# All quarters' fields turned and written out at once, loads and head in another order, two of six pair chunks in three f32r passes

### What does this kernel compute?

```python
e = jnp.stack([tbl_0[ids[:, 0]], ..., tbl_38[ids[:, 38]]], axis=1)     # (2048, 39, 16)
def _cin_layer(x0, xk, W, b):
    out = jnp.einsum('bhd,bmd,shm->bsd', xk, x0, W) + b[None, :, None]
    return jax.nn.relu(out)
x1 = _cin_layer(e, e, W1, b1)        # 128 outputs from 39 x 39 pairs
x2 = _cin_layer(e, x1, W2, b2)       # 128 outputs from 128 x 39 pairs
z = jnp.concatenate([x1.sum(axis=-1), x2.sum(axis=-1)], axis=-1)
h = jnp.concatenate([z, dense_ctx], axis=1)
h = jnp.maximum(h @ W_top1 + b_top1, 0.0)
h = jnp.maximum(h @ W_top2 + b_top2, 0.0)
y = h @ W_top3
```

### What does the change do?

The fields of a tile are turned in five transposes of 128 x 128 blocks of the flat (field, dimension) axis instead of four transposes per quarter, copied out of PSUM in two ScalarE activations, and written to DRAM once per tile, followed by 17 wrapped fields. The rest is spread from DRAM too, in four loads instead of eight. A chunk is now one of two shifts of the first factor (`one`) by one of three of the second (`other`), so a quarter loads two `one` and three `other` blocks of 117 rows instead of one and six. Chunks 4 and 5 get a high part (ScalarE) and a low part (VectorE), and their matmul becomes three f32r passes; their places in `USE_AT` move back. In the head, the weights' high part goes from VectorE to ScalarE, the loads of quarter 0's rest are issued by ScalarE, and the copies of the rest of quarter 1 come behind the spreading of quarter 2.

```diff
-CHUNKS = SHIFTS // CHUNK_SHIFTS
+ONES, OTHERS = 2, 3
+CHUNKS = ONES * OTHERS
+SPLIT = (4, 5)
...
 USE_AT = {(3, 0): (2, 0), (3, 5): (2, 1), (3, 8): (2, 2), (0, 2): (1, 3),
-          (0, 5): (1, 4), (0, 9): (1, 5), (1, 2): (1, CHUNKS)}
-REST_AT = {(0, 9): (2, 0)}
+          (1, 0): (1, 4), (1, 2): (1, 5), (1, 4): (1, CHUNKS)}
+HIGH_AT = {(0, 2): (1, 4), (0, 5): (1, 5)}
+LOW_AT = {(0, 6): (1, 4), (0, 9): (1, 5)}
+REST_AT = {(1, 1): (2, 0)}
...
-X1_AT = (1, 4)
+X1_AT = (1, 5)
...
 # SyncE, head and tile
+            write_fields(0, first=True)
             for quarter in range(AHEAD):
-                if quarter == 2:
-                    copy_rest(1)
-                spread_fields(0, quarter)
+                spread_fields(0, quarter, nth=quarter)
+            copy_rest(1)
...
                 for q in range(QUARTERS):
+                    ahead = q + AHEAD
+                    if ahead < QUARTERS:
+                        spread_fields(t, ahead)
+                    elif ahead > QUARTERS and not last:
+                        spread_fields(t + 1, ahead - QUARTERS)
                     if not (last and q + 2 >= QUARTERS):
                         copy_rest(t * QUARTERS + (q + 2))
-                    if not (last and q + AHEAD >= QUARTERS):
-                        spread_fields(t + (q + AHEAD) // QUARTERS, (q + AHEAD) % QUARTERS)
+                    if ahead == QUARTERS and not last:
+                        wait_spread_read(t)
+                        write_fields(t + 1)
+                        spread_fields(t + 1, 0)
...
 # SyncE, spread_fields (the new order of its loads)
+                if nth != 0:
+                    spread_rest(sp, q)
+                spread_one(0)
+                sp.dma_start(other[SHIFTED:P, p, 0:EXTRA_OTHERS, :],
+                             from_dram(q, other_first(0, CHUNK_SHIFTS), [row, EXTRA], [ONES * row, EXTRA_OTHERS])
+                             ).then_inc(extra_spread[p], 16)
+                spread_other(0)
+                spread_one(1)
+                spread_other(1)
+                spread_other(2)
...
 # ScalarE
+            def keep_fields_t(t, first=False):
...
+                nc.scalar.activation(fields_t[:, 0:whole, :].rearrange("p k b -> p (k b)"), turned[:, 0, :], ACT.Copy)
+                nc.scalar.activation(fields_t[0:LAST_ROWS, whole, :], turned[0:LAST_ROWS, 1, 0:P],
                                      ACT.Copy).then_inc(fields_t_kept, 1)
+            def make_pairs_high(c, quarter):
+                act.wait_ge(pairs_made, quarter * CHUNKS + (c + 1))
...
+                nc.scalar.activation(pairs_high[0:n, SPLIT.index(c), :], pairs[0:n, c, :],
+                                     ACT.Copy).then_inc(pairs_high_made, 1)
...
 # VectorE
-                nc.vector.tensor_copy(fields[:, 0:FIELDS, :], rows[:]).then_inc(fields_copied, 1)
-                nc.vector.tensor_copy(fields[:, FIELDS:XFIELDS, :], rows[:, 0:XFIELDS - FIELDS, :]).then_inc(fields_copied, 1)
+                nc.vector.tensor_copy(fields[:], rows[:]).then_inc(fields_copied, 1)
...
+            def make_pairs_low(c, quarter):
+                s, n = SPLIT.index(c), chunk_size(c)
+                dve.wait_ge(pairs_high_made, quarter * NS + (s + 1))
+                nc.vector.tensor_tensor(out=pairs_low[0:n, s, :], in0=pairs[0:n, c, :],
+                                        in1=pairs_high[0:n, s, :].bitcast(f32),
+                                        op=ALU.subtract).then_inc(pairs_low_made, 1)
...
 # TensorE
-                for d in range(QDIMS):
-                    last_one = nc.tensor.transpose(turned[0:XFIELDS, q % 2, P * d:P * (d + 1)],
-                                                   fields[:, :, QDIMS * q + d], ident[:])
+                for b in range(BLOCKS_T):
+                    n = min(P, FLAT - P * b)
+                    at = P * (b % QDIMS)
+                    last_one = nc.tensor.transpose(turned[0:n, b // QDIMS, at:at + P], flat[:, P * b:P * b + n], ident[:])
...
+                if c in SPLIT:
+                    s = SPLIT.index(c)
+                    pe.wait_ge(pairs_low_made, quarter * NS + (s + 1))
+                    low = pairs_low[0:k, s, :]
+                    nc.tensor.matmul(x1_sum[:], w1_high[0:k, s, :], pairs_high[0:k, s, :], start=(c == 0), stop=False)
+                    nc.tensor.matmul(x1_sum[:], w1_low[0:k, s, :], pairs_high[0:k, s, :], start=False, stop=False)
+                    nc.tensor.matmul(x1_sum[:], w1_high[0:k, s, :], low, start=False, stop=False).then_inc(pairs_used, 1)
+                    return
```

More of the change, by code:

```diff
@@ L28 @@
 SHIFTS = FIELDS // 2 + 1
+ONES, OTHERS = 2, 3
+CHUNKS = ONES * OTHERS
 CHUNK_SHIFTS = 3
-CHUNKS = SHIFTS // CHUNK_SHIFTS
+SPLIT = (4, 5)
+NS = len(SPLIT)
 SHIFTED = CHUNK_SHIFTS * FIELDS
 EXTRA = P - SHIFTED
+EXTRA_OTHERS = 2
 K18, K19 = SHIFTS - 2, SHIFTS - 1
[L34 to L40, removed]
+REST_FIRST = [(EXTRA, FIELDS - K18 - EXTRA), (FIELDS - K18 + EXTRA, K18 - EXTRA + 1)]
+REST_RUNS = [(2, 2, EXTRA + 1, (EXTRA + 1 + K18) % FIELDS, FIELDS - K18 - EXTRA - 1),
+             (1, 2, EXTRA, EXTRA + K19, FIELDS - K19 - EXTRA + 1),
+             (2 * (FIELDS - K18 - EXTRA), 2, FIELDS - K18 + EXTRA, EXTRA, K18 - EXTRA + 1),
+             (2 * (FIELDS - K18 - EXTRA) + 1, 2, FIELDS - K18 + EXTRA, EXTRA + 1, K18 - EXTRA)]
+REST_PAIRS = 2 * sum(n for _, n in REST_FIRST)
 REST = REST_PAIRS + 1
 REST_ROWS = 3 * REST
-XFIELDS = 66
+WRAPPED = ONES * OTHERS * CHUNK_SHIFTS - 1
+SPREAD_ROWS = FIELDS + WRAPPED
+FLAT = FIELDS * DIM
+BLOCKS_T = -(-FLAT // P)
+LAST_ROWS = FLAT - P * (BLOCKS_T - 1)
+OUT_DMAS = 4
 GROUP = 4
@@ L118, in chunk_at, with one_first, other_first @@
     return {**two_ahead, **first_places}.get(here)
+def one_first(i):
+    return ONES - 1 - i
+def other_first(j, shift):
+    return 1 + CHUNKS * shift + ONES * j
 def chunk_runs(c):
-    runs = [(i, CHUNK_SHIFTS, 0, CHUNK_SHIFTS * c + i, FIELDS) for i in range(CHUNK_SHIFTS)]
-    if c < len(EXTRA_PARTNERS):
-        runs.append((SHIFTED, 1, 0, EXTRA_PARTNERS[c], EXTRA))
+    i, j = c % ONES, c // ONES
+    runs = [(u, CHUNK_SHIFTS, one_first(i), other_first(j, u), FIELDS) for u in range(CHUNK_SHIFTS)]
+    if j < EXTRA_OTHERS:
+        runs.append((SHIFTED, 1, one_first(i), other_first(j, CHUNK_SHIFTS), EXTRA))
     return runs
@@ L155, in dlrm_tower @@
         rows = sb("rows", [P, FIELDS, DIM])
-        fields = sb("fields", [P, XFIELDS, DIM])
+        fields = sb("fields", [P, FIELDS, DIM])
         act_fields = sb("act_fields", [P, FIELDS, DIM])
         dve_fields = sb("dve_fields", [P, FIELDS, DIM])
-        fields_t = sb("fields_t", [XFIELDS, 2, QCOLS])
-        one = sb("one", [P, 2, QCOLS], f32r)[:].bitcast(f32)
-        other = sb("other", [P, 2, CHUNKS, QCOLS], f32r)[:].bitcast(f32)
+        fields_t = sb("fields_t", [P, BLOCKS_T, P])
+        one = sb("one", [P, 2, ONES, QCOLS], f32r)[:].bitcast(f32)
+        other = sb("other", [P, 2, OTHERS, QCOLS], f32r)[:].bitcast(f32)
+        dense3 = sb("dense3", [3 * DENSE, BATCH], f32r)
         rest_one = sb("rest_one", [REST, 2, QCOLS])
@@ L164, in dlrm_tower @@
         pairs = sb("pairs", [P, CHUNKS, QCOLS])
+        pairs_high = sb("pairs_high", [P, NS, QCOLS], f32r)
+        pairs_low = sb("pairs_low", [P, NS, QCOLS], f32r)
+        w1_high = sb("w1_high", [P, NS, S1], f32r)
+        w1_low = sb("w1_low", [P, NS, S1], f32r)
         rest_pairs = sb("rest_pairs", [REST, QCOLS])
@@ L206, in dlrm_tower @@
         p1_low = top_parts[:, before_last:2 * before_last]
-        dense_parts = top_parts[0:3 * DENSE, 2 * before_last:2 * before_last + BATCH]
+        dense_parts = dense3[:]
         wt1_dense_parts = rest[0:3 * DENSE, :]
         wt1_whole = wt1_sb[:].rearrange("p c n -> p (c n)")
-        wt1_high = one.rearrange("p a n -> p (a n)").bitcast(f32r)
-        wt1_low = top_parts[:, 2 * before_last + BATCH:2 * before_last + BATCH + 2 * H1]
+        one_parts = one.rearrange("p a i n -> p (a i n)").bitcast(f32r)
+        wt1_high = one_parts[:, 0:2 * H1]
+        wt1_low = one_parts[:, 2 * H1:4 * H1]
         wt2_whole = wt2_sb[:].rearrange("p c n -> p (c n)")
@@ L250, in dlrm_tower @@
         fields_t_kept = sem("fields_t_kept")
-        fields_out = [sem(f"fields_out_{p}") for p in range(2)]
-        one_spread = [sem(f"one_spread_{p}") for p in range(2)]
-        other_spread = [[sem(f"other_spread_{p}_{c}") for c in range(CHUNKS)] for p in range(2)]
+        fields_out = sem("fields_out")
+        spread_begun = sem("spread_begun")
+        spread_read = sem("spread_read")
+        one_spread = [[sem(f"one_spread_{p}_{i}") for i in range(ONES)] for p in range(2)]
+        other_spread = [[sem(f"other_spread_{p}_{j}") for j in range(OTHERS)] for p in range(2)]
+        extra_spread = [sem(f"extra_spread_{p}") for p in range(2)]
         rest_spread = [sem(f"rest_spread_{p}") for p in range(2)]
         pairs_made = sem("pairs_made")
+        pairs_high_made = sem("pairs_high_made")
```

(112 more changed lines are left out.)

63 lines of the change are left out of this document (34 added, 29 removed).

### Where does the old version spend its time?

One profiled execution on the slowest core, in us unless ns is written; L12 is line 12 of the kernel. 1 busy time (PEld: TensorE's weight loads), 2 busy tenths in 40 slices (PEclk: granted clock), 3 DMA queues, 4 the chain that ended last, 5 costly groups with the idle time before them and its releaser, 6 DMA issues.

```text
span 2313.3 us, 44294 instructions
## 1 busy us (share of the span) xinstructions
PE 2191.7 (95%) x9008; PEld 1657.4 (72%) x9008; DVE 1933.3 (84%) x5304; ACT 1785.2 (77%) x6415; POOL 1293.9 (56%) x1185
## 2 busy tenths in 40 slices
PE   0679999999999999999999999999999999999999
PEld 0457777777777777777777777777777777777765
DVE  1368889898898988888898889889888988988882
ACT  0368788788887888888788878878887888888884
POOL 7545655565665656566565656556555655654120
PEclk9999999999999999999999999999999999999989
DMA  3479889888998988899889888988898898888770
GB/s 90 103 171 191 185 181 193 188 182 184 194 190 179 192 189 184 180 196 191 180 185 192 189 177 189 195 187 181 190 191 181 185 195 188 184 183 188 160 129 1
DMA packets 179174, 405.44 MB, mean 175 GB/s; under 512 B 34653, under 2 KB 78601, under 8 KB 178105
## 3 DMA queue, kind: packets, MB, share of 16 engines
q0 software_dynamic: 94528, 257.06, 61.2%
q1 hardware_dynamic: 84374, 146.58, 22.0%
q10 hardware_dynamic: 84, 0.14, 0.0%
HBM read 124.88 MB, written 8.66 MB: 58 GB/s over the span
## 4 chain that ended last, share of the span: by engine, by line
PE 73%; DVE 8%; DMA 7%; issue 5%; POOL 4%; SPq 1%; ACT 1%; DVEq 1%; POOLq 0%; ACTq 0%
PE parts L939 19%; PE parts L941 19%; PE parts L940 19%; PE x_sum L903 13%; DVE lanes L823 3%; DMA rows<-tbl,idx 3%; POOL rows L404 3%; DMA lanes<-lanes 2%; DVE pairs L660 1%; ACT scaled L565 1%; DMA other<-spread_from 1%; PE turned L887 1%; PE parts L970 1%; DVE folded L719 1%; DVE rest_low L679 1%
## 5 line engine op out<-in xcount | busy, mean ns | idle before, releaser
L939 PE MATMUL parts<-w_high,x_high 128*128 128x512 f32 (+1 forms) x2560 | 1151.9, 450 | 23.5 <-DVE lanes L823 21.9
L823 DVE SCALAR_TENSOR_TENSOR lanes<-parts,dve_fields,lanes 128x128 f32<-128x128 f32 x3328 | 951.0, 342 | 163.3 <-PE parts L941 160.3
L565 ACT ACTIVATE lanes<-parts,act_fields 128x128 f32<-128x128 f32 x3072 | 876.7, 401 | 272.1 <-PE parts L941 223.0
L941 PE MATMUL parts<-w_high,x_low 128*128 128x512 f32 (+1 forms) x2560 | 991.0, 387 | 0.0
L940 PE MATMUL parts<-w_low,x_high 128*128 128x512 f32 (+1 forms) x2560 | 990.1, 387 | 0.0
L565 ACT ACTIVATE scaled<-parts,act_fields 128x128 f32<-128x128 f32 x3072 | 841.2, 416 | 125.6 <-PE parts L941 125.5
L404 POOL DMA_INDIRECT rows<-tbl,idx x650 | 804.9, 1238 | 198.2 <-issue 196.3
L939 PEld LDWEIGHTS parts<-w_high,x_high 128*128 128x128 f32 x2560 | 482.5, 188 | 213.9 <-issue 60.1
L432 POOL DMA_DIRECT2D lanes<-scaled x256 | 250.0, 977 | 660.3 <-ACT scaled L565 600.2
L940 PEld LDWEIGHTS parts<-w_low,x_high 128*128 128x128 f32 x2560 | 483.2, 189 | 170.8 <-issue 89.7
L941 PEld LDWEIGHTS parts<-w_high,x_low 128*128 128x128 f32 x2560 | 481.5, 188 | 96.7
(11 more groups left out here) (101 smaller groups left out, 669.6 us busy)
## 6 DMA issues: line engine op xcount, KB each, us to landing
lanes<-scaled POOLq DMA_DIRECT2D x256, 768.0 KB, 7.1
other<-spread_from SPq DMA_DIRECT2D x384, 234.0 KB
lanes<-lanes POOLq DMA_DIRECT2D x256, 192.0 KB, 8.6
one<-spread_from SPq DMA_DIRECT2D x64, 234.0 KB
rows<-tbl,idx POOLq DMA_INDIRECT x650
spread_from<-fields_t SPq DMA_DIRECT2D x64, 132.0 KB
other<-spread_from SPq DMA_DIRECT2D x64, 88.0 KB
rest<-rest SPq DMA_DIRECT2D x63, 70.0 KB
```

The lines of the kernel that those rows point to most:

```text
L565: last_one = nc.scalar.activation(into, parts[:, g % BANKS, S2 * j:S2 * (j + 1)], ACT.Copy, scale=act_fields[:, m, i:i + 1])
L823: nc.vector.scalar_tensor_tensor(out=into, in0=part, scalar=scale, in1=into if made else b2_rows[:], op0=ALU.mult, op1=ALU.add).then_inc(t ...
L939: nc.tensor.matmul(into, high, w2_high[:, w], start=True, stop=False)
L941: nc.tensor.matmul(into, low, w2_high[:, w], start=False, stop=True).then_inc(parts_made, 1)
```

### What were the times without the change?

| what | value |
|---|---|
| median of 3 runs | 2307.98 us |
| the profiled execution's own time / its span | 2315.33 us / 2313.3 us |
| TensorE busy (PE) | 2191.7 us, 95% |
| VectorE busy (DVE) | 1933.3 us, 84% |
| ScalarE busy (ACT) | 1785.2 us, 77% |
| GpSimd busy (POOL) | 1293.9 us, 56% |
| granted TensorE clock, mean | 0.993 |
| L903 matmuls of pairs into x_sum, busy | 396.8 us in 768 records (two for each of 384 f32 matmuls) |
| L887 transposes, busy | 40.0 us in 256 |

### Did it help?

The kernel now needs 3.2% more time.

The changed kernel takes 2383.27 us (median of 4 runs, 2374.6 to 2388.94) against 2309.82 us before, ratio 1.0316 with a 95% interval of 1.0275 to 1.0358. The forecast was 2270 us, between 2250 and 2295.

The account below looks back on a forecast made before the run. TensorE was taken to set the pace in the steady tiles, as long as VectorE gives banks back in time. 2308 - 22 - 19 - 12 + 15 = 2270 us, 8 times in 10 between 2250 and 2295 us.

Parts of the forecast that it names:

- Three f32r passes in place of one f32 matmul for two chunks: TensorE, steady tiles: three f32r passes take 0.69 us against 0.86 us, for two chunks in each of 64 quarters; gains 22 us.
- Fewer transposes: TensorE's stream: 256 transposes of 0.11 us each become 80, gaining 19 us.
- An earlier head: Head: TensorE's 10.4 us wait for VectorE's lanes goes, 10 us, plus 2 us from the earlier first quarter.
- VectorE frees banks late: VectorE subtracts twice more a quarter, 1.3 us; with five banks its backlog sometimes reaches TensorE, an estimated 15 us lost.
- strongest way to slower: VectorE becomes pacer, or ScalarE holds banks: 86 us plus about 5 us against 53 gained, 2346 us; slower by over 0.3%: 0.07.
- the gains forecast, 53 us: Whole kernel: gains of 22 us from pair chunks, 19 us from transposes and 12 us from the head.

### Why was the prediction wrong?

**The main cause, which the prediction lacked.** It looked at what the change does to matmuls, transposes and large loads, and took the rest's two small copies (SBUF to SBUF, once a quarter) as unchanged. They went from 35 to 37 rows. With 37 rows the copy in the head landed 13.45 us after its issue, with 35 rows 4.45 us. Padding the rest to 40 rows, and nothing else, took the changed kernel from 2383.27 to 2236.55 us, so this one number of rows costs 147 us, twice the whole loss of 73. Put alone into the kernel before, 37 rows took it only from 2310 to 2333 us: most of the 147 us arises only together with the rest of the change, above all with the once-a-tile write and the loads that wait for it, as the next paragraph shows. The packets show the reason. With 37 rows the 74 packets of the head's two copies ran one at a time, from 70.74 to 82.37 us; with 40 rows up to 9 ran at once and all 80 were done within 2 us; with 35 rows up to 8 ran at once. The Trainium skill, "DMA: Bandwidth & Descriptors", section "Why a DMA increments its semaphore by 16 and not by 1", says that a DMA uses the largest number of engines up to 16 that divides its slowest dimension on both sides, and by that rule it is one for 37 rows. The trace agrees.

**How it reached TensorE.** In two ways. The copies came late for the rest's own matmul, 17.1 us of waits between 300 and 2150 us, and the writes and loads issued behind the copies came late too: the once-a-tile write to DRAM took 16.5 us from its issue to the first load behind it, where it took 8.4 with 40 rows, VectorE stopped for the rest's loads (76.0 us in that part), and TensorE stopped for VectorE (68.2 us). After a stop of 6.15 us its passes were 0.43 us apart instead of 0.23, at a granted clock of 1.2 GHz. The Trainium skill, "TensorE: Matmul & The Clock Gate", section "Part 1: The HAM clock gate", describes such a fall after idling, and the trace agrees. With 37 rows kept, removing either way alone gave little: 34 us with loads that wait for no write, 25 us with the copies issued ahead of the loads, 99 us with both.

**Three f32r passes in place of one f32 matmul for two chunks, 22 us: right.** One f32 matmul holds TensorE 0.86 us and three f32r passes 0.69 us, as forecast. Putting the two chunks back into f32 cost 18 us in the changed kernel and 26 us in the version whose loads waited for no write.

**Fewer transposes, 19 us: right in price.** Each still takes 0.11 us and 176 are gone. No run took them alone.

**An earlier head, 12 us: too small, and hidden.** The forecast was that TensorE's early waits for VectorE's lanes would go, and they did: between 57 and 300 us they fell from 12.6 to 2.2 us. But 10.7 us of waits for the late copies stand there now, against 3.9. In the changed kernel the end of the first tile (the p_t reduction) came at 218.3 us instead of 225.9, a gain of 7.6 us. In the padded one it came at 196.8, 29 us earlier. The step missed that the gathers end earlier: the first fields are copied at 53.17 us instead of 59.95, because the weights' cast (w_high) moved off VectorE and their subtraction (w_low) behind that copy: two gathers that had taken 3.38 and 5.08 us beside them now take 0.94 us each.

**VectorE frees banks late, 15 us lost: wrong, it was none.** Its added subtractions cost 0.68 us each, as priced, but in the padded kernel TensorE waits 6.5 us for lanes between 300 and 2150 us against 8.2 us before, with VectorE 89% busy. VectorE still waits 102.9 us for parts there. The prediction's strongest way to slower, VectorE as the pacer at 2346 us, was not the one that came: putting the two chunks back into f32, which takes the 128 subtractions away, made the changed kernel slower.

**The sum, once the row count is right.** By the spans, the padded kernel gains 2313.3 - 2234.8 = 78.5 us: 29.1 up to the first tile's p_t reduction, 47.6 from there to the last tile's (1999.4 us become 1951.8) and 1.8 after it. Of the 47.6, fifteen sixteenths of the 22 and 19 us are 38, and TensorE's waits between 300 and 2150 us are 12 us shorter (11.0 against 22.8). So the gains forecast, 53 us, were all there and more. Even without the fault of the rows the forecast of 2270 us would have been 33 us too high and the time below its range, mainly by two terms: the head gave 29 us and not 12, and the 15 us lost to VectorE never came. The step that failed was the silent one: that the DMAs which the change keeps also keep their time. The rest's copies, put at nothing in the sum, cost 147 us.

**What stays open.** With 40 rows, loads that wait for no write were 22 us slower than loads that do (2258.58 against 2236.55 us). VectorE then waited 18.6 us for GpSimd's copies of lanes, against 2.1 us. The cause was not looked for. So with 37 rows, too, loads that wait for no write may have had such a cost, and the 34 and 99 us above may be too small by it.

### What carries over to other kernels?

When a change alters the number of rows (partitions) of any DMA, even of a small one off the path, treat its landing time as new: avoid a count like 37 that only one engine can take, pad to one that many can share, and look at what is issued behind it on the same queue. The runs here tried 35, 37 and 40 rows only. When several waits appear at once, take them away together as well as one by one, as each can hide the others. And where an expected gain turns to a loss, compare the landing time of every DMA of the two traces by name before blaming the engine that was nearly full.

### What did the runs show of the hardware?

An SBUF-to-SBUF copy of 37 rows took 11.5 to 14.7 us to land in the heads of the kernels with 37 rows, and one of 35 rows 4.45 us, though the first moves only 6% more. Its 2 KB packets ran one at a time. A write issued right behind 37-row copies took 9.41 us to land, and the issue of an 8 KB DMA behind them held SyncE's queue 4.89 us, against 1.41 us with 40 rows.

GpSimd's gathers were held up by VectorE in the head of the kernel before. They take 0.94 us each, and two take 3.38 and 5.08 us while VectorE casts and subtracts the 4992 columns of W2 (GpSimd's and then VectorE's timeline of the kernel before):

```profile
11.01 0.94 POOL L404 DMA_INDIRECT rows<-tbl,idx  x1 [0.30 <-issue]
12.25 3.38 POOL L404 DMA_INDIRECT rows<-tbl,idx  x1 [0.30 <-issue]
15.93 5.08 POOL L404 DMA_INDIRECT rows<-tbl,idx  x1 [0.30 <-issue]
```

```profile
12.05 2.76 DVE L775 CAST w_high<-lanes 128x4992 fp32r<-128x4992 f32 x1 [9.04 <-DMA lanes<-w_t]
14.85 5.36 DVE L777 TENSOR_TENSOR w_low<-lanes,w_high 128x4992 fp32r<-128x4992 f32 x1
```

In the changed kernel ScalarE does the cast from 11.98 us on, in 4.36 us, and the gathers at that time take 0.94 or 0.95 us. VectorE's subtraction, now at 53.57 us and 5.37 us long, again holds up a gather, which takes 5.37 us from 54.43 us on. The Trainium skill, "GPSIMD Engine Reference", section "Specifications", says that GpSimd shares its SBUF interfaces with VectorE, with contention for VectorE instructions in a 2-port mode or with two SBUF inputs. The subtraction has two SBUF inputs, and the trace agrees with its 5.08 and 5.37 us; no row shows in which mode the cast ran.
